# Where the transposes of the last attention blocks stand in TensorE's order

### Which function is being tuned?

```python
ll = jnp.einsum('bhnqd,bhnkd->bhnqk', qw, kw) * scale           # local scores, causal
lg = jnp.einsum('bhsd,bhgd->bhsg', q, kg) * scale               # scores with the 32 global keys
attn = jax.nn.softmax(jnp.concatenate([ll, lg], axis=-1), axis=-1)
o = jnp.einsum('bhnqk,bhnkd->bhnqd', a_loc, vw).reshape(B, H, S, HD)
o = o + jnp.einsum('bhsg,bhgd->bhsd', attn[..., W:], vg)
o = o.transpose(0, 2, 1, 3).reshape(B, S, H * HD)
return x + jnp.einsum('bse,ed->bsd', o, w_out)
```

### What was edited?

The turns 2, 3 and 4 (third and fourth window, global keys) leave the end of their own step. They now stand in the next step, behind the scores of its windows 0 and 1. Then come the scores of windows 2 and 3, and then both kinds of values of the step before, window by window in the local ones, each window behind its own turn. ScalarE copies these three turns at the head of the step, ahead of the exponentials of windows 0 and 1. The projections 4 and 5 (values) stand behind turn 1; at g = 0 projection 5 now goes to bank `ob[0]`, behind VectorE's read of the output product, and no longer to `ob[1]`. In the first step the projections no longer stand between the scores. VectorE takes projections 0 to 2 ahead of the third reciprocal.

```diff
@@ -1099,7 +1099,7 @@
 
                 if m < 4:
                     return (xb + ob)[m]
-                return ob[1] if beside_output else ob[m - 4]
+                return ob[5 - m] if beside_output else ob[m - 4]
 
             block = s3.enter_context(nc.Block())
 
@@ -1133,8 +1133,10 @@
                             wait(pe, o_evac, 2 * i - 5 + m)
                         elif m == 4:
                             pe.wait_ge(a_evac, i * USES + (4 if beside_output else 3))
+                        elif m == 5 and beside_output:
+                            pe.wait_ge(out_read, b * 1)
                         elif m == 5:
-                            pe.wait_ge(a_evac, i * USES + (5 if beside_output else 4))
+                            pe.wait_ge(a_evac, i * USES + 4)
                         o = project_bank(m, beside_output)
                         if m < 4:
                             w2, blk = (wq2, wk2)[m // 2], 2 * g + m % 2
@@ -1169,13 +1171,13 @@
                 def values_local(b, g):
 
                     i, par = b * G + g, g % 2
-                    pe.wait_ge(turn_evac, i * TURNS + W)
                     pe.wait_ge(a_evac, B * G * USES if isinstance(i, int) and i == B * G - 1 else (i + 2) * USES)
                     if g == 0:
                         wait(pe, out_read, b * 1)
-                    for p in range(2):
-                        wait(pe, o_evac, i * 2 + p - 1)
-                        for w in range(W):
+                    wait(pe, o_evac, i * 2)
+                    for w in range(W):
+                        pe.wait_ge(turn_evac, i * TURNS + w + 1)
+                        for p in range(2):
                             for c in (2 * p, 2 * p + 1):
                                 r0 = HD * (c % 2)
                                 pe.matmul(ob[p][r0:r0 + HD, w * P:(w + 1) * P],
@@ -1251,29 +1253,24 @@
                     scores(b, g, 0)
                     scores(b, g, 1)
                     if before_it:
+                        turn(*before_it, (2, 3, 4), True)
+                    scores(b, g, 2)
+                    scores(b, g, 3)
+                    if before_it:
                         values_local(*before_it)
-                    else:
-                        project(*after_it, (0, 1))
-                    scores(b, g, 2)
-                    if before_it:
                         values_global(*before_it)
-                    scores(b, g, 3)
                     if after_it:
-                        project(*after_it, (0, 1, 2, 3) if before_it else (2, 3))
+                        project(*after_it, (0, 1, 2, 3))
                     turn(b, g, (0,), after_it)
                     if last and g == G - 1:
                         last_output(range(G - 1))
                     if beside:
                         output(b - 1, (0, 1))
                     turn(b, g, (1,), after_it)
-                    if after_it:
-                        project(*after_it, (4,), beside)
                     if beside:
                         output(b - 1, (2, 3))
-                    turn(b, g, (2,), after_it)
                     if after_it:
-                        project(*after_it, (5,), beside)
-                    turn(b, g, (3, 4), after_it)
+                        project(*after_it, (4, 5), beside)
 
                 def all_global_values():
 
@@ -1296,6 +1293,7 @@
                         step(b, g)
                 for g in range(G):
                     step(B - 1, g, last=True)
+                turn(B - 1, G - 1, (2, 3, 4), False)
                 values_local(B - 1, G - 1)
                 values_global(B - 1, G - 1)
                 last_output((G - 1,))
@@ -1388,15 +1386,13 @@
 
                 def step(b, g, first=False, last=False):
                     after_it = None if last and g == G - 1 else (b if g < G - 1 else b + 1, (g + 1) % G)
-                    parts = ((), (), ()) if first else ((("ff",), ("ff+",), ("s",)), (("1+e",), (0,), (1,)),
+                    parts = ((), (), ()) if first else ((("ff",), ("ff+",), ()), (("1+e",), (0,), (1,)),
                                                         ((2,), (3,), ("silu",)), (("s*silu",), ("x+",), ()))[g]
                     beside = g == 0 and not first
                     if g == 0:
                         wait(dve, mask_set, b * 1)
                     mask_scores(b, g, 0)
                     mask_scores(b, g, 1)
-                    if first and g == 0:
-                        take(*after_it, (0, 1))
                     if g == G - 1 and not last:
                         low_part(b + 1)
                     for part in parts[0]:
@@ -1408,14 +1404,16 @@
                     if g == G - 1 and not last:
                         dve.wait_ge(sy_read, (b * G + g) * W + W)
                         dve.tensor_copy(maskb[:, :, P:KEYS], gm_all[:, b + 1, :, :]).then_inc(mask_set, 1)
-                    if after_it and not (first and g == 0):
-                        take(*after_it, (0, 1))
+                    if after_it:
+                        take(*after_it, (0, 1, 2))
                     invert(b, g, 2)
                     if after_it:
-                        take(*after_it, (2, 3))
+                        take(*after_it, (3,))
                     for part in parts[1]:
                         finish(b - 1, part)
                     invert(b, g, 3)
+                    if beside:
+                        finish(b - 1, "s")
                     if after_it:
                         take(*after_it, (4, 5), beside)
                     for part in parts[2]:
@@ -1484,17 +1482,19 @@
                 def step(b, g, first=False, last=False):
                     if g == G - 1 and not last:
                         high_part(b + 1)
+                    before_it = None if first and g == 0 else (b if g else b - 1, (g - 1) % G)
+                    if before_it:
+                        save_turned(*before_it, (2, 3, 4))
                     exps(b, g, 0)
                     exps(b, g, 1)
-                    if not (first and g == 0):
+                    if before_it:
                         for f in range(2):
-                            save_values(b if g else b - 1, (g - 1) % G, f)
+                            save_values(*before_it, f)
                     exps(b, g, 2)
                     exps(b, g, 3)
-                    save_turned(b, g, (0, 1, 2))
+                    save_turned(b, g, (0, 1))
                     if last and g == G - 1:
                         sigmoid_part(b)
-                    save_turned(b, g, (3, 4))
                     if g == 0 and not first:
                         sigmoid_part(b - 1)
 
@@ -1510,6 +1510,7 @@
                         step(b, g)
                 for g in range(G):
                     step(B - 1, g, last=True)
+                save_turned(B - 1, G - 1, (2, 3, 4))
                 for f in range(2):
                     save_values(B - 1, G - 1, f)
```

### Where does the old version spend its time?

The page is one execution under the profiler, slowest core; times in us unless marked ns, Lnnn a source line. Parts: engine busy times, 40 slices in busy tenths (PEclk is TensorE's granted clock), DMA queues, the critical chain, the costliest instruction groups (busy, mean ns, idle before and its releaser), DMA issues.

```text
span 792.9 us, 19337 instructions
## 1 busy us (share of the span) xinstructions
PE 740.2 (93%) x6062; PEld 642.6 (81%) x6062; DVE 517.5 (65%) x2109; ACT 441.3 (56%) x1467; POOL 426.2 (54%) x539
## 2 busy tenths in 40 slices
PE   3999999997999998999999999999999999999996
PEld 2888888887999986788877877877877877877875
DVE  5977777644353635675785685686686587587584
ACT  3232333324343324786685686686686687577673
POOL 4485555544313401766566566566576476467463
PEclk9999999999999999999999999999999999999999
DMA  9810000102242301000001000000000000000001
GB/s 269 268 41 25 24 27 24 34 30 85 74 146 86 90 18 32 14 15 5 15 12 31 11 14 28 13 14 28 10 17 28 10 17 28 10 17 28 11 19 41
DMA packets 43786, 33.88 MB, mean 43 GB/s; under 512 B 3904, under 2 KB 38720, under 8 KB 43712
## 3 DMA queue, kind: packets, MB, share of 16 engines
q1 hardware_dynamic: 39040, 23.60, 10.2%
q0 software_dynamic: 4096, 8.40, 3.6%
q10 hardware_dynamic: 576, 1.05, 0.4%
HBM read 20.98 MB, written 12.06 MB: 42 GB/s over the span
## 4 chain that ended last, share of the span: by engine, by line
PE 17%; issue 14%; ACT 12%; POOL 10%; DVE 8%; POOLq 0%; DVEq 0%; ACTq 0%
ACT ex L1460 11%; PE bank L1224 7%; POOL prob L1539 6%; PE bank L1213 5%; POOL probg L1539 4%; DVE sm L1318 3%; PE bank L1163 2%; DVE nmx L1318 1%; ACT oT L1471 1%; DVE kT L1338 1%; PE bank L150 1%; PE bank L152 1%; PE bank L151 1%; DVE rec L1327 1%; PE bank L1284 0%
## 5 line engine op out<-in xcount | busy, mean ns | idle before, releaser
L1460 ACT ACTIVATE ex<-sm,nmx 128x160 f32<-128x160 f32 x512 | 211.7, 417 | 51.8 <-DVE nmx L1318 49.9
L1539 POOL TENSOR_TENSOR prob<-ex,rec 128x512 f32<-128x512 f32 x128 | 133.4, 1042 | 163.5 <-DVE rec L1327 163.2
L1318 DVE CUSTOM_DVE_ANT_0 sm<-bank,maskb 128x160 f32<-128x160 f32 x512 | 133.3, 320 | 35.5 <-PE bank L1163 17.3
L1478 ACT ACTIVATE pT<-bank 128x512 f32<-128x512 f32 x128 | 72.9, 590 | 87.5 <-PE bank L1213 87.5
L1163 PEld LDWEIGHTS bank<-kT,qT 64*128 64x128 f32 x1024 | 79.0, 186 | 24.7 <-issue 21.2
L582 ACT ACTIVATE sil<-bank 128x512 f32<-128x512 f32 x64 | 38.3, 598 | 108.4 <-PE bank L152 106.0
L1460 ACT ACTIVATION_READ_ACCUMULATOR ex<-sm,nmx 128x1 f32 x512 | 96.9, 189 | 0.0
L1163 PE MATMUL bank<-kT,qT 64*128 64x160 f32 x1024 | 96.3, 310 | 0.0
L1341 DVE COPY vv<-bank 128x512 f32<-128x512 f32 x64 | 43.5, 680 | 75.3 <-PE bank L152 75.1
L1213 PE MATMUL bank<-ident,prob 128*128 128x128 f32 x512 | 75.8, 278 | 14.6 <-POOL probg L1539 7.6
L316 POOL DMA_INDIRECT xg_dram<-xn_all,dest_all x64 | 65.1, 1018 | 29.8 <-issue 17.1
(11 more groups left out here) (217 smaller groups left out, 1681.0 us busy)
## 6 DMA issues: line engine op xcount, KB each, us to landing
xg_dram<-zeros SPq DMA_DIRECT2D x1, 2560.0 KB, 11.8
xgr<-xg_dram SPq DMA_DIRECT2D x8, 320.0 KB, 3.6
eo_dram<-late SPq DMA_DIRECT2D x8, 320.0 KB, 2.7
xn_all<-in_L_attn_x SPq DMA_DIRECT2D x8, 256.0 KB, 5.2
wge<-in_L_ffn_rg SPq DMA_DIRECT2D x8, 256.0 KB, 3.7
wue<-in_L_ffn_ru SPq DMA_DIRECT2D x8, 256.0 KB, 3.8
wde<-in_L_ffn_rd SPq DMA_DIRECT2D x8, 256.0 KB, 2.9
x_fin<-in_L_attn_x SPq DMA_DIRECT2D x8, 256.0 KB, 2.8
```

What stands on the lines that cost most here:

```text
L1318: t = dve.tensor_tensor_reduce(out=sm[w % 2][:, c0 + c, :], in0=o[:, c * KEYS:(c + 1) * KEYS], in1=maskb[:, w, :], scale=-1.0, scalar=BIG, ...
L1460: t = act.activation(ex[w % 2][:, c, :], sm[w % 2][:, c, :], ACT.Exp, bias=nmx[w % 2][:, c:c + 1], scale=-1.0, accum_out=ssum[w % 2][:, c: ...
L1478: act.activation(dst, o[:], ACT.Copy).then_inc(turn_evac, 1)
L1539: t = pool.tensor_tensor(dst[:, w, :, :], ex[w % 2][:, :, k0:k1], rec[w % 2][:].unsqueeze(2).to_broadcast([P, HG, k1 - k0]), ALU.mult)
```

### How long did it take before?

| | |
|---|---|
| median of 3 runs | 795.12 us (794.31 to 795.36) |
| profiled execution: time, span | 794.94 us, 792.9 us |
| granted TensorE clock | 0.995 of full speed |
| busy share of the span: TensorE matmul, its weight loads | 93%, 81% |
| VectorE, ScalarE, GpSimd | 65%, 56%, 54% |

### Faster or slower?

The edit cost 1.1% of the run time.

| | before | after |
|---|---|---|
| median | 794.75 us | 803.35 us (802.78 to 804.49) |
| ratio to before, 95% interval | 1 | 1.0109 (1.0092 to 1.0127) |
| span of the profiled execution | 792.9 us | 800.7 us |
| mean granted TensorE clock | 0.995 | 0.985 |

The kernel became 1.1% slower. The waits of TensorE's weight loads after the change, in a stretch of the same length (430 to 783 us), answer to the earlier trace rows: total, times, longest.

What follows compares the result with a forecast made beforehand. TensorE was taken as the limit, busy 95.4 of 100 us. About 26 us of stalls removed, less 14 us for turn 4, 2 for window 3's scores and 1 for the first step, gave 9 us: 786 us, range 778 to 797.

Steps and rivals of the forecast that it cites:

- Behind the next step's first scores the divisions should be done.: Turns 2 and 3, moved into the next step, no longer wait for GpSimd's division: all 14.6 us in 355 us go.
- A new wait of turn 4 for the copy of turn 2: Turn 4 reuses turn 2's bank with only turn 3 between: 0.4 to 0.5 us a step, 14 us in 32 steps.
- 7 us for the waits ahead of the output product and the key projections: Most of TensorE's 5.5 and 3.4 us waits there go: earlier projection 2 on VectorE, more time for ScalarE's value copies.
- 2 us for scores that follow sooner on VectorE's masks: Scores of window 3 now follow sooner on VectorE's masks: a loss of 2 us.
- 26 us of stalls taken away in 32 steps: TensorE's weight-load stalls: 21.6 us removed in about 26 steps, taken as about 26 us in all 32 steps.
- 1 us for the first step: The first step of the kernel was charged a loss of 1 us.
- The way to the other side: ScalarE's copies delay exponentials 1.6 us; late divisions stall turns 1 and 3 about 0.5 us a step: 802 us; slower: 0.16.

Runs made afterwards that it cites:

- both repairs: Kernel after, with VectorE's loop written out and, in the last step, ScalarE's copy of turn 2 ahead of the feed-forward exponential: 784.56 us, ratio 0.988.

### Why was the prediction wrong?

I had forecast 786 us, 9 us faster; the kernel became 8.6 us slower. The main cause is VectorE's jump back at the head of each sequence of the loop, a stretch of 2.6 us in which it starts nothing. The change made the projections of the values the last work of TensorE's step, so VectorE's copies of them ended 1.05 us behind the next step's first scores and not 0.28 us ahead of them. The idle stretch follows these copies, the next masks came late, and TensorE stood idle for 1.0 to 1.2 us waiting for them. With VectorE's loop alone written out, the changed kernel fell from 803.35 to 787.57 us and the old kernel from about 794 to 786.83 us. By the ratios to the old kernel in the same round, the jump costs 14.9 us with the change and 7.5 us without, and that difference of 7.4 us is nearly the whole slowdown. The second cause is the tail, the stretch from the last step's first scores to the end, 3.3 us by the ratios and 4.0 by the medians: with ScalarE's copy of the third window's transposed probabilities put ahead of its exponential again in the last step, the changed kernel took 799.38 us. The 20 ordinary steps of sequences 1 to 7 did get faster, by 0.33 us each, and paid part of it back.

So the 17.6 us between forecast and result are three things: 7.4 us of jump, 3.3 us or so of tail, and 7 us that the new order does not give even with both places put right, where it is worth about 2 us and not 9.

A "turn" below is the transposition of the probabilities of one window (turns 0 to 3) or of the global keys (turn 4); "g = 0" is the first of the four steps of a sequence, which also holds an output product. Point by point:

- **"Behind the next step's first scores the divisions should be done."** Right. The waits for GpSimd's division, 14.6 us in 355 us, all vanished from the trace after.
- **A new wait of turn 4 for the copy of turn 2, 0.4 to 0.5 us in each step.** Right: 11.2 us in 23 waits, 0.49 us each.
- **7 us for the waits ahead of the output product and the key projections, as VectorE takes a projection earlier and ScalarE has longer for its copies.** This is the step that failed first. The waits, 5.5 and 3.4 us, are gone from the trace after, but the lateness behind them is not. In the old kernel they took 1.1 and 0.7 us at a time in the five steps that VectorE enters by its jump; in the g = 0 steps of sequences 1 and 7, without a jump, the output product waited 0.5 us and the key projections not at all. With VectorE's loop written out, the old kernel's wait ahead of the output product fell to 0.6 us each and the other one was gone. So about 6 of the 8.9 us were the price of the jump, which stays with the new order. In the trace after it comes back at another place: scores wait for VectorE's masks, 7.5 us in 353 us.
- **2 us for scores that follow sooner on VectorE's masks.** This failed with it. I had named window 3 and given 2 us without a row for it. The kernel's own trace had the warning: TensorE's scores of window 2 wait for VectorE to read those of window 0, and at the head of a sequence VectorE's first mask came 2.53 us behind the first scores, behind 2.81 us of idle VectorE, against 0.95 us inside a sequence (562.27 behind 561.32). Putting VectorE's last copies later could only push it further. It came at 3.68 us, later than the 3.2 us at which TensorE wants those scores in an ordinary step. The five steps entered by a jump grew by 10.0 us in all: about 3 us of it (5 x 0.61) is what g = 0 steps without a jump grew by too, and the rest is the longer wait and the clock behind it.
- **26 us of stalls taken away in 32 steps.** Too much, and not for the credit above alone. The 355 us that I had read hold 24 steps, not 26, and the wait for the division stood only in the ordinary steps of sequences 2 to 6 there, 15 of them, 0.97 us each on the weight loads. Less the 0.49 us of turn 4 they should have shrunk by 0.48 us; they shrank by 0.33, and no run shows where the rest went. A g = 0 step had no such wait to give back: where no jump is in play it grew from 19.59 to 20.20 us, by turn 4's wait and by the last projection of the values, which now waits for VectorE's read of the output product (2.1 us in six waits).
- **1 us for the first step.** It became 1.5 us shorter instead, 11.68 us after 13.16.
- **The clock** was not in the sum at all. After three of the five waits at the heads the granted clock showed 0.50, 1.2 GHz, for a few us, after two it stayed at full. With 12 useless transposes at each head the changed kernel, its tail put right, took 796.52 us instead of 799.38, and the clock stayed at 1.00 at the heads. The steps with clock lost took 23.49 to 23.91 us, those with TensorE kept busy about 22.4, so the clock is worth 1.1 to 1.5 us at each of three heads, roughly 4 of the 10.0 us. The Trainium skill, "TensorE: Matmul & The Clock Gate", Part 1, says that the gate's share follows how busy the engine has been lately and names two states for it, 1.2 and 2.4 GHz; the trace agrees, 0.50 at 608 to 610 us behind a wait and 1.00 at 602 to 606 us.
- **The tail** was not in the sum either. TensorE's order there changed little, ScalarE's did: the exponential of the feed-forward part, which waits for GpSimd's weighting of the gathered rows, stood behind the copy of turn 2 and now stands ahead of it, with turn 4 waiting 2.28 us for that copy and the clock at 0.57 or 0.58 for 4 us behind it.
- **The way to the other side** that I named ended near the measured time, 802 us, by coincidence. Turns 1 and 3 do not wait for late exponentials: the trace after has no line in which they do, and with VectorE's jump taken out and ScalarE's copies still ahead of the exponentials the waits at the heads were gone and an ordinary step kept its 12.73 us.

With both repairs the changed kernel took 784.56 us, 0.988 of the old one (0.9864 to 0.9897), where the old one with its loop written out took 0.9906 (0.989 to 0.9923). So the idea in itself is worth about 2 us, not 9, and since the intervals touch even that is not certain.

What stays open: what the 2.6 us of VectorE at the jump consist of. Written out, the loop shows no such stretch; the trace names nothing that VectorE waits for. One trace of it is in the queues: the queue q14, of kind "instruction", moved 47 packets with VectorE's loop and 31 without, in the old kernel and in the changed one, about three packets less for each of five jumps. That VectorE waits for these packets is likely by that, but not shown. The jumps of the other engines were not tried. The Trainium skill, "Advanced Engine Details and Errata", Control Flow Timing, gives an always-taken branch about 51 ns and a compare-and-branch about 108 ns; the idle stretch here is 2.62 us, so these figures do not account for it, and the measurement decides. Whether a given wait of 1.0 to 1.2 us lowers the clock could not be told from its length: 1.05 and 1.16 us left it at full, 1.02, 1.18 and 1.20 us did not.

### What carries over to other kernels?

Price a reordering at the place where the loop starts anew, not in its middle: an engine may start nothing for microseconds there, and work moved to the end of the body delays everything behind the jump. Ask of every wait that a change is to take away whether it stands in all steps or only behind the jump; one that stands only there may come back elsewhere. When work crosses from one step into the next, read every engine's list in the first and the last step too; a wait for a slow side branch that now stands ahead of a copy holds up TensorE. And a new wait of 1 us on TensorE can cost more than 1 us, because its clock may fall: here by 1.1 to 1.5 us more at three of five heads.

### What did the runs show of the hardware?

- VectorE's jump back in the loop: 2.62 us (after) and 2.81 us (before) without an instruction. Writing out its loop alone gave 7.5 us in the kernel before, 0.94%, for five jumps, and took 16 packets off the queue q14 of kind "instruction" (47 to 31).
- Half clock behind short waits: behind a wait of 1.02 us the granted clock fell to 0.50 and 16 score products took 2.90 us, behind one of 1.05 us it stayed at 1.00 and they took 2.27. 2.8 us were gained by giving TensorE 1.3 us of useless work in each of six places.
